# Self attention on full rows: four masked key copies, exponentials two at a time, one shared ring of banks

## The chip, the cores and the metric

The kernel runs on one core of a Trainium2 chip. The metric is the device time of one execution in microseconds (us). Three runs of the kernel before took 1300.69, 1301.03 and 1301.63 us; their median, 1301.03 us, is the time that a change is measured against. One further execution was recorded by the hardware profiler; all rows below come from it. An engine is named as the profile names it: PE (TensorE; PEld are its weight loads), DVE (VectorE), ACT (ScalarE), POOL (GpSimd), SP (SyncE, which here only issues DMAs).

## What is computed

Four layers, each an attention block and a feed-forward block with residuals, on x of 4 batches x 512 tokens x 128 features. The change concerns only the self attention at the head of the last feed-forward block:

```
hn = layernorm(x) * ln1_g + ln1_b
q, k, v = hn @ wq + bq, hn @ wk + bk, hn @ wv + bv      # 16 heads of 8 features
scores = q . k / sqrt(8);  attn = softmax(scores over 512 keys);  o = attn @ v
x = x + (o @ wo + bo)
```

So there are 4 batches x 16 heads, each with a score matrix of 512 x 512. After it come a router, eight experts of which each token uses one, and the output.

## The kernel before: how the work is laid out

The five engines run programs written out ahead, and wait for each other by semaphores. The order on every engine comes from one function, `order` (line 2570). For a stretch of work it takes generators (streams) that each stand for one task, with a list of fractions of the stretch; `weave` (line 128) merges the pieces by their fractions, ties by the position of the stream. All engines merge the same lists, so that they agree on the order. An engine executes its instructions in that order: an instruction that waits holds up what stands behind it.

Self attention works on a group of four heads at a time: group s = 0 to 15 is batch s // 4 and heads 4g to 4g + 3 with g = s % 4. The four heads lie in partitions 0-31, 32-63, 64-95, 96-127, each with 24 rows of head data (q and k are split into parts so that products at the faster fp32r rate lose little), and row 24 for the maximum. The streams of a group are:

- `first` (lines 951, 1405): PE multiplies the rows of the batch by a selection matrix, twice two accumulated products of 128 x 128 on 512 columns, for queries (into `QS`) and keys (into `KS`). ACT copies each out of PSUM; the copy of the keys writes -1 into row 24 by a bias column (`minus`).
- `second` (lines 962, 2015): the raw scores, only for the maxima. For each of four blocks of 128 queries and each pair of heads, PE makes two products of 32 rows into two neighbouring PSUM banks, and one DVE reduction (line 2022) takes the maximum over 2 x 512 keys. There are 8 pairs in a group.
- `maxima` (lines 976, 1418, 2354): PE transposes the maxima (line 980), ACT copies them (line 1421), SP issues four DMAs (line 2357) that write them into row 24 of `QS`.
- `third` (lines 983, 1424): the scores, transposed, now with the maximum subtracted. For each of four blocks of 128 keys and each head one product of 32 rows on 512 queries, and one exponential on ACT (line 1430). There are 16 of each in a group.
- `fourth` (lines 993, 1433): the values. For each block of keys four products, one per head, side by side in column groups of 32, accumulated over the blocks in bank 7. Operands are plain fp32, which takes two instructions each, so 8 instructions form a set. ACT copies bank 7 to `OT` (line 1438) when the fourth set is done.

PSUM has eight banks. `Banks.take` hands out single banks and `take_pair` two neighbours, in rotation; PE waits until the last reader of the bank is done. Before, self attention had banks 0 to 3 for raw pairs and all single products, banks 4 to 6 for the products of `third`, and bank 7 for the values:

```
k = 4 + (4 * c + j) % 3                    # third, line 988
banks.only(range(4), True)                 # hook "self", line 1137
exps = slot[0:8] + [...]                   # 18 places of 512 exponentials, line 252
```

The loop over steps i = 0 to 18 (line 2648) is a software pipeline: step i does `first` of group i, `second` of group i - 1, `maxima` and `third` of group i - 2, `fourth` of group i - 3:

```
streams.append((first(i), [0.03, 0.09]))
streams.append((second(i - 1), [0.01 + 0.122 * n for n in range(8)]))
streams.append((maxima(i - 2), [0.07]))
streams.append((third(i - 2), [0.25 + 0.046 * n for n in range(16)]))
streams.append((fourth(i - 3), [0.0, 0.06, 0.12, 0.18, 0.5]))
```

Some steps have more: the layer norms, value projection and query and key projections of the next batch (`self_norms` in steps 2, 6, 10), the output projection of a finished batch (`tail4` in steps 7, 11, 15), its routing (`route3` in steps 8, 12, 16), the placing of tokens (`place3` in step 14), and in step 0 the `tail` of the block before. Steps 3, 4, 5, 9 and 13 have none of these and are called plain.

Of the kernel before, what the change touches and what calls it, by code (L numbers as in the profile page):

```python
# [8 lines left out]
F32 = mybir.dt.float32  # L9
F32R = mybir.dt.float32r  # L10
# [147 lines left out]
def idle(n):  # L158
    for _ in range(n):
        yield  # L160
# [6 lines left out]
def program(nc, A, out):  # L167
    with ExitStack() as ctx:
        def sb(name, cols, dt=F32):
            return ctx.enter_context(nc.sbuf_tensor(name, [128, cols], dt))  # L170
# [7 lines left out]
        def mm(e, o, l, r, first=True, last=True):  # L178
            return e.matmul(o, l, r, start=first, stop=last, skip_group_check=True)  # L179
# [6 lines left out]
        with nc.sbuf_tensor("CX", [128, 10240], F32) as CXt:  # L186
            CX = CXt
# [4 lines left out]
            RR = RRt  # L192
        RB = sb("RB", 8192)
        S0 = sb("S0", 1280)
        S1 = sb("S1", 1024)
        S2 = sb("S2", 1408)
        STG = sb("STG", 2 * 512, F32R)
# [10 lines left out]
        ident = sb("ident", 128)  # L208
        tri = sb("tri", 128)
        ones = sb("ones", 128)  # L210
        msk = sb("msk", 48)
        rev = sb("rev", 32)
        bias = sb("bias", 8 * 128)
        b1t = sb("b1t", 64)
# [28 lines left out]
        slot = [PT[:, 512 * i:512 * i + 512] for i in range(10)]  # L243


        QN = [[STG[:, 0:512], STG[:, 512:1024]], [QB[:, 3072:3584], QB[:, 3584:4096]]]
        KNv = [[KN[:, 0:512], KN[:, 512:1024]], [KB[:, 3072:3584], KB[:, 3584:4096]]]
        QS = [QB[:, 512 * n:512 * n + 512] for n in range(3)]
        KS = [KB[:, 512 * n:512 * n + 512] for n in range(3)]
        MXs = [KB[:, 4096 + 16 * n:4112 + 16 * n] for n in range(2)]  # L250
        MTs = [KB[:, 4608 + 128 * n:4736 + 128 * n] for n in range(2)]
        exps = slot[0:8] + [MT[:, :], mkb[:, 0:1024].bitcast(F32), mkb[:, 1024:2048].bitcast(F32), S1[:, 512:1024], OC[:, 512:1024]]
        exps += [CX[:, c:c + 512] for c in (1536, 2048, 2560, 4096 + 1536, 4096 + 4864, 4096 + 5376)]
        SELm = RR[:, 6144:8192].rearrange("p (k g n) -> p k g n", k=4, g=4)

        KM = [CX[:, 4096 + 1232 * n:4096 + 1232 * n + 1232].rearrange("p (b r k) -> p b r k", b=4, r=4) for n in range(2)]
# [88 lines left out]
        class Self:  # L345
# [1 line left out]

            vd, scale, ready = 8, r8, "l3s"
            wq, wk, wv, wo = w4[:, 0:128], w4[:, 128:256], w4[:, 256:384], one(w4[:, 384:512])
            bq, bk, minus = cols[:, 17:18], cols[:, 18:19], cols[:, 19:20]  # L350

        a4 = Self()
        units = [(kind, b) for kind in ("l0x", "l0f", "l1x", "l2x", "l2f", "l3x") for b in range(NB)]
# [90 lines left out]
        def qs_free(s):  # L444

            if s >= 3:
                return scored.at("s", s - 3, 3, 3)
            return finT.at(23, 3) if s >= 2 else scored.at(22, 3, 3)

        def ks_free(s):  # L450
            return scored.at("s", s - 3, 3, 3) if s >= 3 else scored.at(23, 3, 3)


        before = {2: 0, 3: 1, 8: 2, 9: 3, 10: 8, 11: 9, 20: 10, 21: 11, 22: 20, 23: 21}
# [32 lines left out]
        def tensor(e, w):  # L487
# [474 lines left out]
            def second(s):  # L962
                Q, K = QS[s % 3], KS[s % 3]
                w.wait_ge(*qact.at("s", s))
                w.wait_ge(*kact.at("s", s))
                for t in range(4):
                    for p2 in range(2):
                        k, frees = banks.take_pair(rmax, "s", s, t, p2)
                        for free in frees:
                            w.wait_ge(*free)  # L970
                        for j in (2 * p2, 2 * p2 + 1):
                            m = mm(e, PS[:, k + j % 2, :], Q[32 * j:32 * j + 32, 128 * t:128 * t + 128], K[32 * j:32 * j + 32, :])
                        m.then_inc(*raw("s", s, t, p2))
                        yield

# [7 lines left out]
            def third(s):  # L983
                Q, K = QS[s % 3], KS[s % 3]
                w.wait_ge(*mq[s % 2].at("s", s))
                for c in range(4):
                    for j in range(4):
                        k = 4 + (4 * c + j) % 3
                        w.wait_ge(*banks.take_at(k, expd, "s", s, c, j))
                        mm(e, PS[:, k, :], K[32 * j:32 * j + 32, 128 * c:128 * c + 128], Q[32 * j:32 * j + 32, :]).then_inc(*scored("s", s, c, j))  # L990
                        yield

            def fourth(s):
                b, g, par = s // 4, s % 4, s // 4 % 2
                vv = V4[par].rearrange("p (c h k) -> p c h k", c=4, h=16)
                w.wait_ge(*banks.take_at(7, ots, "s", b, g))
                w.wait_ge(*vprep.at("s", b))
                for c in range(4):
                    w.wait_ge(*expd.at("s", s, c, 3))
                    for j in range(4):  # L1000
                        m = mm(e, PS[32 * j:32 * j + 32, 7, :], vv[:, c, 4 * g + j, :], exps[eslots.of(weighed, "s", s, c, j)], c == 0, c == 3)
                    m.then_inc(*weighed("s", s, c))
                    for j in range(4):
                        weighed.also("s", s, c, j)
                    yield
                yield

# [125 lines left out]
            def hook(name, places=()):  # L1133
                if name == "banks":
                    banks.only(places)
                elif name == "self":
                    banks.only(range(4), True)
                elif name == "experts3":
                    banks.only(range(8))

# [7 lines left out]
        def scalar(e, w):  # L1148
# [256 lines left out]
            def first(s):  # L1405
                w.wait_ge(*projected.at("s", s))
                w.wait_ge(*qs_free(s))
                e.activation(QS[s % 3], PS[:, banks.of(qact, "s", s), :], ACT.Copy).then_inc(*qact("s", s))
                yield
                w.wait_ge(*kproj.at("s", s))  # L1410
                w.wait_ge(*ks_free(s))
                e.activation(KS[s % 3], PS[:, banks.of(kact, "s", s), :], ACT.Identity, bias=a4.minus, scale=1.0).then_inc(*kact("s", s))
                yield

            def second(s):
# [7 lines left out]

            def third(s):
                for c in range(4):
                    for j in range(4):
                        p, free = eslots.take(weighed, "s", s, c, j)
                        w.wait_ge(*free)
                        w.wait_ge(*scored.at("s", s, c, j))
                        e.activation(exps[p], PS[:, banks.of(expd, "s", s, c, j), :], ACT.Exp, bias=0.0, scale=a4.scale).then_inc(*expd("s", s, c, j))  # L1430
                        yield

            def fourth(s):
# [73 lines left out]
        def vector(e, w):  # L1507
# [507 lines left out]
            def second(s):  # L2015
                w.wait_ge(*(mxT.at("s", s - 2) if s >= 2 else scored.at(23, 3, 3)))
                for t in range(4):
                    for p2 in range(2):
                        k = banks.of(rmax, "s", s, t, p2)
                        w.wait_ge(*raw.at("s", s, t, p2))  # L2020
                        o = MXs[s % 2].rearrange("p (j t) -> p t j", t=4)[:, t, 2 * p2:2 * p2 + 2]
# [4 lines left out]
                yield  # L2026

            def third(s):
                yield from idle(16)

            def fourth(s):
                yield from idle(5)
# [537 lines left out]
        def order(norm, ahead, front, back, tail, prepare, route, capacity, l2_prepare, self_norms, first, second, maxima, third, fourth, tail4,  # L2570
# [74 lines left out]
                hook({21: "l3x1"}.get(i, ""))  # L2645
            weave((back(23), [0.06, 0.31, 0.38, 0.56, 0.63, 0.81, 0.88]), (tail(22), [0.05 * n for n in range(9)]), (self_norms(0), 20))
            hook("self")
            for i in range(19):
                b, g = i // 4, i % 4
                streams = []  # L2650
                if i < 16:
                    streams.append((first(i), [0.03, 0.09]))
                if 1 <= i <= 16:
                    streams.append((second(i - 1), [0.01 + 0.122 * n for n in range(8)]))
                if 2 <= i <= 17:
                    streams.append((maxima(i - 2), [0.07]))
                    streams.append((third(i - 2), [0.25 + 0.046 * n for n in range(16)]))
                if i >= 3:
                    streams.append((fourth(i - 3), [0.0, 0.06, 0.12, 0.18, 0.5]))
                if i == 0:  # L2660
# [139 lines left out]
```

## Time and profile before

| what | value |
|---|---|
| median of three runs | 1301.03 us |
| the profiled execution's own time | 1294.49 us |
| its span, first to last instruction | 1292.7 us |
| granted TensorE clock, mean over the span | 0.79 |
| busy share of the span: PE, PEld, DVE, ACT, POOL | 78%, 41%, 47%, 33%, 16% |
| 15 steps of self attention, from maxima to maxima | 324 us |

A row with a start, a duration and a line is one instruction, or several merged (x8 means eight). A clock of 1.00 is 2.4 GHz, one of 0.50 is 1.2 GHz; values between them are means over a stretch in which both occur. Matmuls overlap in the engine, so that a PE that is busy need not be working at its peak.

### The profile page before, as it was taken

The numbers are of one execution on the slowest core, as the hardware profiler recorded it, in microseconds if no ns is written. First come the engines' busy times: TensorE is split into PE (matmuls) and PEld (weight loads), VectorE is DVE, ScalarE is ACT, GpSimd is POOL, SyncE is SP. The second block draws the span as 40 slices with busy tenths as digits, with TensorE's granted clock in tenths as the row PEclk, the third lists the DMA queues.
The fourth block names the chain that finished last, engine by engine and source line by source line (L and its number), as shares of the span: only waits on it lengthen the run. The fifth ranks groups of instructions, "written<-read, shape, count | busy, mean of one in ns | idle before, by whom it ended". The sixth has DMA issues, their size and how long they took to land.

```text
span 1292.7 us, 14399 instructions
## 1 busy us (share of the span) xinstructions
PE 1007.1 (78%) x5226; PEld 530.4 (41%) x5226; DVE 606.7 (47%) x1598; ACT 431.1 (33%) x863; POOL 203.8 (16%) x200
## 2 busy tenths in 40 slices
PE   4787857877677773957988887699889889988792
PEld 2343534544333332744753333333343343335562
DVE  5345734335454442346334434755665565633431
ACT  2333323322331230112313234246454455453231
POOL 1000234042421111034111001100100000200222
PEclk8889968889776765987789789667776667768986
DMA  9200011121360001110010000000000000000112
GB/s 302 119 1 1 13 54 45 55 73 35 112 203 8 6 4 37 45 53 16 1 39 1 1 1 1 1 1 1 1 1 1 1 1 5 13 17 15 53 58 63
DMA packets 46285, 47.10 MB, mean 36 GB/s; under 512 B 5541, under 2 KB 36285, under 8 KB 45832
## 3 DMA queue, kind: packets, MB, share of 16 engines
q1 hardware_dynamic: 42120, 38.19, 9.5%
q0 software_dynamic: 4096, 7.99, 2.0%
q8 instruction: 43, 0.70, 0.2%
q14 instruction: 26, 0.21, 0.1%
HBM read 28.58 MB, written 17.83 MB: 36 GB/s over the span
## 4 chain that ended last, share of the span: by engine, by line
PE 58%; DVE 18%; issue 9%; ACT 5%; POOL 3%; DMA 3%; SPq 1%; another core or an unknown queue 1%; POOLq 0%; DVEq 0%; ACTq 0%
PE PS L179 51%; DVE KB L1623 3%; DVE KB L2022 3%; PE PS L635 3%; DVE Ht L1527 1%; PE PS L1102 1%; POOL OT L2231 1%; DVE st L1514 1%; ACT CX L1430 1%; POOL d L2305 1%; DMA QB<-KB 1%; DVE OT L1666 1%; SPq L2357 1%; POOL ve L2214 1%
## 5 line engine op out<-in xcount | busy, mean ns | idle before, releaser
L2022 DVE TENSOR_REDUCE KB<-PS 128x2 fp32r<-128x1024 f32 x128 | 154.4, 1223 | 109.2 <-PE PS L179 107.7
L1270 ACT ACTIVATE PT<-PS 77x512 f32<-77x512 f32 x192 | 98.3, 591 | 177.5 <-PE PS L179 172.9
L179 PE MATMUL PS<-CX 32*77 32x512 f32 (+2 forms) x896 | 129.5, 593 | 18.5 <-DVE OT L1666 6.7
L179 PE MATMUL PS<-QB,KB 32*128 32x512 f32 x256 | 117.8, 624 | 17.0 <-DMA QB<-KB 10.0
L2214 POOL TENSOR_TENSOR ve<-ve,nh 128x4 f32<-128x4 f32 x40 | 41.6, 1039 | 543.2 <-DVE ve L1522 541.7
L1623 DVE TENSOR_REDUCE KB<-PS 128x16 fp32r<-128x1232 f32 x48 | 69.1, 1440 | 70.1 <-PE PS L179 70.1
L179 PE MATMUL PS<-RA,RB 128*128 x152 | 89.4, 674 | 10.0 <-issue 3.7
L179 PE MATMUL PS<-KB,QB 32*128 32x512 f32 x256 | 82.5, 621 | 15.6 <-DVE KB L2022 4.5
L179 PEld LDWEIGHTS PS<-QB,KB 32*128 32x128 f32 x256 | 50.8, 233 | 75.8 <-ACT PT L1430 20.5
L179 PEld LDWEIGHTS PS<-CX 32*128 32x128 f32 (+1 forms) x896 | 47.7, 194 | 66.4 <-issue 24.3
L179 PE MATMUL PS<-PT,VB 77*32 77x512 f32 x384 | 58.7, 687 | 14.0 <-DVE KB L1623 9.8
L1430 ACT ACTIVATE PT<-PS 128x512 f32<-128x512 f32 x112 | 59.9, 612 | 28.2 <-PE PS L179 27.9
L179 PEld LDWEIGHTS PS<-KB,QB 32*128 32x128 f32 x256 | 30.8, 229 | 65.4 <-issue 26.0
L179 PE MATMUL PS<-PT,RB 128*32 128x512 f32 x224 | 56.7, 850 | 0.0
L179 PE MATMUL PS<-RB,PT 128*128 128x128 f32 (+2 forms) x352 | 52.6, 314 | 5.0 <-DVE PT L1646 3.7
L179 PE MATMUL PS<-KB 32*77 32x512 f32 x192 | 54.5, 983 | 0.0
L179 PEld LDWEIGHTS PS<-RB,PT 128*128 128x128 f32 (+2 forms) x352 | 49.4, 216 | 11.7 <-issue 5.9
L179 PE MATMUL PS<-HT,S 128*128 128x512 f32 x56 | 44.3, 891 | 11.8 <-DVE KB L1623 7.7
L1430 ACT ACTIVATE CX<-PS 128x512 f32<-128x512 f32 x78 | 42.0, 606 | 29.4 <-PE PS L179 29.2
L1844 DVE TENSOR_TENSOR OT<-OT,PS 128x256 f32<-128x256 f32 x46 | 19.3, 419 | 64.7 <-ACT OT L1325 56.1
L179 PE MATMUL PS<-RA,PT 128*128 (+1 forms) x304 | 43.5, 287 | 7.9 <-issue 2.8
L1325 ACT ACTIVATE OT<-PS 128x256 f32<-128x256 f32 x46 | 17.7, 384 | 82.5 <-PE PS L179 66.3
(295 smaller groups left out, 1714.4 us busy)
## 6 DMA issues: line engine op xcount, KB each, us to landing
RB<-d SPq DMA_DIRECT2D x16, 256.0 KB
o<-CX SPq DMA_DIRECT2D x10, 256.0 KB, 3.2
RA<-in_l_w SPq DMA_DIRECT2D x1, 2304.0 KB, 10.0
d<-OT SPq DMA_DIRECT2D x2, 1024.0 KB, 7.5
RB<-in_l_w SPq DMA_DIRECT2D x1, 2048.0 KB
RA<-in_l_w SPq DMA_DIRECT2D x1, 2048.0 KB, 15.7
d<-OT SPq DMA_DIRECT2D x2, 960.0 KB, 11.6
o<-PT SPq DMA_DIRECT2D x6, 256.0 KB, 2.3
```

What stands on the lines that cost most here:

```text
L179: return e.matmul(o, l, r, start=first, stop=last, skip_group_check=True)
L635: m = e.transpose(PS[:, k, 128 * hg:128 * hg + 128], outputs_at(key, hg)[:, 128 * j:128 * j + 128], ident[:, :])
L1102: m = e.transpose(PS[:, k, 128 * c:128 * c + 128], slot[i % 3][:, 128 * c:128 * c + 128], ident[:, :])
L1270: e.activation(slot[s][0:NK, :], PS[0:NK, 4 + j, :], ACT.Exp, bias=0.0, scale=a.scale).then_inc(*expd(i, r, j))
L1325: e.activation(hid0[i % 3], PS[:, banks.of(d0e, "h", i), 0:256], ACT.Silu).then_inc(*a0e("s", i))
L1430: e.activation(exps[p], PS[:, banks.of(expd, "s", s, c, j), :], ACT.Exp, bias=0.0, scale=a4.scale).then_inc(*expd("s", s, c, j))
L1514: m = e.bn_stats(s6[:, 6 * t:6 * t + 6], src[:, 128 * t:128 * t + 128])
L1527: m = e.tensor_scalar(dst[:, 128 * t:128 * t + 128], src[:, 128 * t:128 * t + 128], s2[:, t, 0:1], inv[:, t:t + 1], ALU.subtract, ALU.mult)
L1623: e.tensor_reduce(o, PS[:, 0:4, 0:308].rearrange("p i (r k) -> p i r k", k=NK), AX, ALU.max).then_inc(*rmax(i, t))
L1844: e.tensor_tensor(P, P, PS[:, banks.of(d0e, "h", i), 256:512], ALU.mult).then_inc(*d0e("h", i))
L2022: e.tensor_reduce(o, PS[:, k:k + 2, :], AX, ALU.max).then_inc(*rmax("s", s, t, p2))
L2214: e.tensor_tensor(ve[:, 8 * par + 4:8 * par + 8], ve[:, 8 * par:8 * par + 4], nh[:, :], ALU.pow).then_inc(*rstd(*key))
```

## The change

Each group now has four copies of its keys, one for each head; a copy holds the keys of its head and zeros in the rows of the three other heads. So the products of `second` and `third` take all 128 rows of the queries. ACT makes the four copies from one PSUM bank, with a column of `msk` as scale (ones in the rows of that head) and another as bias. Scores are made and exponentiated in pairs of heads (j and j + 2) in two neighbouring banks. Banks 0 to 6 are one pool: the pairs of `second` and `third` share the three pairs 0-1, 2-3 and 4-5, and single products get bank 6. There are five places for a pair of exponentials instead of eighteen for one. In the loop, `first` moves to 0.45 and 0.5, the eight pairs of `third` run from 0.4 of one step to 0.4 of the next, and the sets of `fourth` stand between them.

```diff
+        with nc.sbuf_tensor("SR", [128, 1024], F32R) as SRt:
+            SR = SRt
...
-        KNv = [[KN[:, 0:512], KN[:, 512:1024]], [KB[:, 3072:3584], KB[:, 3584:4096]]]
+        KNv = [[KN[:, 0:512], KN[:, 512:1024]], [QB[:, 1536:2048], QB[:, 2048:2560]]]
         QS = [QB[:, 512 * n:512 * n + 512] for n in range(3)]
-        KS = [KB[:, 512 * n:512 * n + 512] for n in range(3)]
-        MXs = [KB[:, 4096 + 16 * n:4112 + 16 * n] for n in range(2)]
-        MTs = [KB[:, 4608 + 128 * n:4736 + 128 * n] for n in range(2)]
-        exps = slot[0:8] + [MT[:, :], mkb[:, 0:1024].bitcast(F32), mkb[:, 1024:2048].bitcast(F32), S1[:, 512:1024], OC[:, 512:1024]]
-        exps += [CX[:, c:c + 512] for c in (1536, 2048, 2560, 4096 + 1536, 4096 + 4864, 4096 + 5376)]
+        KS = [[KB[:, 2048 * n + 512 * m:2048 * n + 512 * m + 512] for m in range(4)] for n in range(3)]
+        MXs = [SR[:, 512 + 16 * n:528 + 16 * n] for n in range(2)]
+        MTs = [SR[:, 544 + 128 * n:672 + 128 * n] for n in range(2)]
+        exps = [PT[:, 1024 * n:1024 * n + 1024] for n in range(4)] + [mkb[:, :].bitcast(F32)]
...
         def qs_free(s):
             if s >= 3:
-                return scored.at("s", s - 3, 3, 3)
+                return scored.at("s", s - 3, 3, 1)
...
@@ second, PE
-                        for j in (2 * p2, 2 * p2 + 1):
-                            m = mm(e, PS[:, k + j % 2, :], Q[32 * j:32 * j + 32, 128 * t:128 * t + 128], K[32 * j:32 * j + 32, :])
+                        for j in (p2, p2 + 2):
+                            m = mm(e, PS[:, k + j // 2, :], Q[:, 128 * t:128 * t + 128], K[j])
@@ third, PE
-                    for j in range(4):
-                        k = 4 + (4 * c + j) % 3
-                        w.wait_ge(*banks.take_at(k, expd, "s", s, c, j))
-                        mm(e, PS[:, k, :], K[32 * j:32 * j + 32, 128 * c:128 * c + 128], Q[32 * j:32 * j + 32, :]).then_inc(*scored("s", s, c, j))
+                    for p2 in range(2):
+                        k, frees = banks.take_pair(expd, "s", s, c, p2)
+                        for free in frees:
+                            w.wait_ge(*free)
+                        for j in (p2, p2 + 2):
+                            m = mm(e, PS[:, k + j // 2, :], K[j][:, 128 * c:128 * c + 128], Q)
+                        m.then_inc(*scored("s", s, c, p2))
                         yield
@@ fourth, PE
-                    w.wait_ge(*expd.at("s", s, c, 3))
+                    w.wait_ge(*expd.at("s", s, c, 1))
...
-                    banks.only(range(4), True)
+                    banks.only(range(7), True)
@@ first, ACT
-                e.activation(KS[s % 3], PS[:, banks.of(kact, "s", s), :], ACT.Identity, bias=a4.minus, scale=1.0).then_inc(*kact("s", s))
+                for n in range(4):
+                    m = e.activation(KS[s % 3][n], PS[:, banks.of(kact, "s", s), :], ACT.Identity, bias=msk[:, 46 + n:47 + n],
+                                     scale=msk[:, 42 + n:43 + n])
+                m.then_inc(*kact("s", s))
@@ third, ACT
-                        e.activation(exps[p], PS[:, banks.of(expd, "s", s, c, j), :], ACT.Exp, bias=0.0, scale=a4.scale).then_inc(*expd("s", s, c, j))
+                        k = banks.of(expd, "s", s, c, p2)
+                        e.activation(exps[p].rearrange("p (a n) -> p a n", a=2), PS[:, k:k + 2, :], ACT.Exp, bias=0.0,
+                                     scale=a4.scale).then_inc(*expd("s", s, c, p2))
@@ order
-                    streams.append((first(i), [0.03, 0.09]))
+                    streams.append((first(i), [0.45, 0.5]))
                 if 1 <= i <= 16:
                     streams.append((second(i - 1), [0.01 + 0.122 * n for n in range(8)]))
                 if 2 <= i <= 17:
                     streams.append((maxima(i - 2), [0.07]))
-                    streams.append((third(i - 2), [0.25 + 0.046 * n for n in range(16)]))
+                    scores[i], values[i] = third(i - 2), fourth(i - 2)
+                    streams.append((islice(scores[i], 5), [0.4 + 0.125 * n for n in range(5)]))
+                    streams.append((islice(values[i], 2), [0.68, 0.93]))
                 if i >= 3:
-                    streams.append((fourth(i - 3), [0.0, 0.06, 0.12, 0.18, 0.5]))
+                    streams.append((scores[i - 1], [0.025 + 0.125 * n for n in range(4)]))
+                    streams.append((values[i - 1], [0.18, 0.43, 0.52]))
```

## Rows read from the trace of the kernel before

**Rows 1.** The page, parts 1 and 2: busy time; the span in 40 slices of 32.3 us.

```profile
PE 1007.1 (78%) x5226; PEld 530.4 (41%) x5226; DVE 606.7 (47%) x1598; ACT 431.1 (33%) x863; POOL 203.8 (16%) x200
...
PE   4787857877677773957988887699889889988792
...
PEclk8889968889776765987789789667776667768986
```

**Rows 2.** Windows: stretch, busy us of PE, PEld, DVE, ACT, POOL, granted clock, DMA.

```profile
828.00:857.00 29.00, 23.66 (x72) 9.66 (x71) 16.68 (x41) 12.67 (x24) 3.30 (x3) 0.51 0.00 1
857.00:892.00 35.00, 32.76 (x139) 11.57 (x138) 19.18 (x16) 19.98 (x40) 0.00 (x0) 0.71 0.00 1
892.00:909.00 17.00, 15.53 (x71) 6.07 (x70) 10.36 (x12) 10.01 (x20) 0.00 (x0) 0.70 0.00 0
...
977.00:995.00 18.00, 17.23 (x70) 5.40 (x69) 10.89 (x17) 10.00 (x20) 0.21 (x1) 0.69 0.01 2
...
1044.50:1069.00 24.50, 21.64 (x101) 10.30 (x97) 13.20 (x24) 11.67 (x22) 0.89 (x1) 0.64 0.00 1
1069.00:1088.00 19.00, 18.23 (x76) 6.43 (x72) 10.14 (x11) 10.00 (x20) 0.00 (x0) 0.68 0.01 1
...
1109.00:1129.00 20.00, 18.45 (x96) 7.71 (x96) 12.95 (x21) 10.25 (x20) 1.27 (x1) 0.84 0.01 1
```

**Rows 3.** Line 980, the transposes of maxima: duration ns min/median/max, first and last start.

```profile
L980 PE MATMUL PS<-ident,KB x16: 276/382/415, 828.0 to 1152.0; 128*16 128x128 f32 x16
```

**Rows 4.** Timeline of the second plain step, PE, then ACT: start, us, work, idle before.

```profile
874.66 0.38 PE L980 MATMUL PS<-ident,KB 128*16 128x128 f32 x1
...
878.87 0.50 PE L179 MATMUL PS<-QB,KB 32*128 32x512 f32 x1
...
887.15 1.94 PE L179 MATMUL PS<-CX,RB 128*32 128x512 f32 x8
889.01 0.79 PE L179 MATMUL PS<-KB,QB 32*128 32x512 f32 x2
...
891.87 0.28 PE L980 MATMUL PS<-ident,KB 128*16 128x128 f32 x1
...
882.76 4.11 ACT L1430 ACTIVATE PT<-PS 128x512 f32<-128x512 f32 x8
```

**Rows 5.** Windows, same columns: one stretch at the full clock, one after self attention.

```profile
907.95:911.50 3.55, 3.55 (x26) 0.97 (x29) 1.97 (x11) 1.55 (x3) 1.02 (x1) 1.00 0.01 1
1180.00:1230.00 50.00, 39.38 (x229) 29.19 (x227) 21.27 (x72) 14.00 (x37) 9.89 (x11) 0.92 0.14 41
```

**Rows 6.** Timeline, all engines, in and just behind the stretch at the full clock.

```profile
908.99 0.71 PE L179 MATMUL PS<-KB,RR 128*128 128x512 f32 x2
...
909.27 0.27 ACT L1421 ACTIVATE KB<-PS 16x128 fp32r<-16x128 f32 x1 [0.61 <-PE PS L980]
...
910.09 0.61 PE L179 MATMUL PS<-PT,RB 128*32 128x512 f32 x3
910.62 0.18 PEld L179 LDWEIGHTS PS<-KB,QB 32*128 32x128 f32 x2 [0.84 <-ACT KB L1412]
910.62 0.50 PE L179 MATMUL PS<-KB,QB 32*128 32x512 f32 x2
...
911.05 1.06 PE L179 MATMUL PS<-PT,RB 128*32 128x512 f32 x8
911.17 1.23 DVE L2022 TENSOR_REDUCE KB<-PS 128x2 fp32r<-128x1024 f32 x1 [1.51 <-PE PS L179]
...
913.06 0.49 PE L179 MATMUL PS<-QB,KB 32*128 32x512 f32 x1 [0.95 <-DMA QB<-KB]
...
913.60 0.60 ACT L1430 ACTIVATE PT<-PS 128x512 f32<-128x512 f32 x1 [3.17 <-PE PS L179]
```

**Rows 7.** Line 1408, 1392: copies of 128x512 with no column, and with two columns.

```profile
L1408 ACT ACTIVATE QB<-PS x16: 597/598/598, 809.4 to 1107.2; 128x512 fp32r<-128x512 f32 x16
...
L1392 ACT ACTIVATE HT<-PS,cols x4: 777/777/777, 792.3 to 1006.1; 128x512 f32<-128x512 f32 x4
```

**Rows 8.** Timeline at the start of the stage: last tail product, first raw pair.

```profile
814.49 1.16 PE L179 MATMUL PS<-S,OC 128*128 128x128 f32 x8 [0.69 <-ACT OC L1281]
...
816.52 0.49 PE L179 MATMUL PS<-KB,QB 32*128 32x512 f32 x2 [0.87 <-DVE X L1698]
```

More of the change, by code:

```diff
@@ L210, in program @@
         ones = sb("ones", 128)
-        msk = sb("msk", 48)
+        msk = sb("msk", 52)
         rev = sb("rev", 32)
@@ L349, in program @@
             wq, wk, wv, wo = w4[:, 0:128], w4[:, 128:256], w4[:, 256:384], one(w4[:, 384:512])
-            bq, bk, minus = cols[:, 17:18], cols[:, 18:19], cols[:, 19:20]
+            bq, bk = cols[:, 17:18], cols[:, 18:19]
         a4 = Self()
@@ L446, in qs_free @@
             if s >= 3:
-                return scored.at("s", s - 3, 3, 3)
+                return scored.at("s", s - 3, 3, 1)
             return finT.at(23, 3) if s >= 2 else scored.at(22, 3, 3)
         def ks_free(s):
-            return scored.at("s", s - 3, 3, 3) if s >= 3 else scored.at(23, 3, 3)
+            return scored.at("s", s - 3, 3, 1) if s >= 3 else scored.at(23, 3, 3)
         before = {2: 0, 3: 1, 8: 2, 9: 3, 10: 8, 11: 9, 20: 10, 21: 11, 22: 20, 23: 21}
@@ L998, in fourth @@
                 for c in range(4):
-                    w.wait_ge(*expd.at("s", s, c, 3))
+                    w.wait_ge(*expd.at("s", s, c, 1))
                     for j in range(4):
-                        m = mm(e, PS[32 * j:32 * j + 32, 7, :], vv[:, c, 4 * g + j, :], exps[eslots.of(weighed, "s", s, c, j)], c == 0, c == 3)
+                        E = exps[eslots.of(weighed, "s", s, c, j % 2)]
+                        m = mm(e, PS[32 * j:32 * j + 32, 7, :], vv[:, c, 4 * g + j, :], E[:, 512 * (j // 2):512 * (j // 2) + 512], c == 0, c == 3)
                     m.then_inc(*weighed("s", s, c))
-                    for j in range(4):
-                        weighed.also("s", s, c, j)
+                    for p2 in range(2):
+                        weighed.also("s", s, c, p2)
                     yield
@@ L1425, in third @@
                 for c in range(4):
-                    for j in range(4):
-                        p, free = eslots.take(weighed, "s", s, c, j)
+                    for p2 in range(2):
+                        p, free = eslots.take(weighed, "s", s, c, p2)
                         w.wait_ge(*free)
-                        w.wait_ge(*scored.at("s", s, c, j))
-                        e.activation(exps[p], PS[:, banks.of(expd, "s", s, c, j), :], ACT.Exp, bias=0.0, scale=a4.scale).then_inc(*expd("s", s, c, j))
+                        w.wait_ge(*scored.at("s", s, c, p2))
+                        k = banks.of(expd, "s", s, c, p2)
+                        e.activation(exps[p].rearrange("p (a n) -> p a n", a=2), PS[:, k:k + 2, :], ACT.Exp, bias=0.0,
+                                     scale=a4.scale).then_inc(*expd("s", s, c, p2))
                         yield
@@ L2020, in second @@
                         w.wait_ge(*raw.at("s", s, t, p2))
-                        o = MXs[s % 2].rearrange("p (j t) -> p t j", t=4)[:, t, 2 * p2:2 * p2 + 2]
+                        o = MXs[s % 2].rearrange("p (h l t) -> p t l h", h=2, l=2)[:, t, p2, :]
                         e.tensor_reduce(o, PS[:, k:k + 2, :], AX, ALU.max).then_inc(*rmax("s", s, t, p2))
@@ L2028, in third @@
             def third(s):
-                yield from idle(16)
+                yield from idle(8)
             def fourth(s):
@@ L2647, in order @@
             hook("self")
+            scores, values = {}, {}
             for i in range(19):
@@ L2722 @@
     rows = lambda v: _np.broadcast_to(v.reshape(1, -1), (128, v.size))
-    msk = _np.zeros((128, 48), _np.float32)
+    msk = _np.zeros((128, 52), _np.float32)
     part = _np.arange(128) % 32
@@ L2728 @@
         msk[:, 36 + n] = part // 16 == n
+    for n in range(4):
+        msk[:, 42 + n] = _np.arange(128) // 32 == n
+        msk[:, 46 + n] = -1.0 * (part == 24) * msk[:, 42 + n]
     sel = _np.zeros((4, 4, 128, 128), _np.float32)
```

## Prediction

> **What bounds the kernel now.** I read the page first: PE is busy 78% of the span, and over the slices of self attention (about 828 to 1152 us) its digits are 8 and 9 while the granted clock stands at 6 and 7 tenths [rows 1]. So the engine is occupied, but for much of the time at 1.2 GHz. Next the windows: two plain steps took 35 us, others 17, 18 and 19, so 89 us for five, 17.8 each; in the first two PE was busy 32.8 of 35 us at a clock of 0.71, DVE only 19.2 and ACT 20.0 [rows 2]. The 16 transposes of maxima run from 828.0 to 1152.0, so 15 steps take 324 us [rows 3]. Fifteen plain steps would take 267; the other 57 us belong to norms, tails, routing and placing. Examples are the 29 us of a step with norms, 24.5 with routing, 20 with a tail [rows 2].
>
> The timeline of a plain step shows three parts [rows 4]. From the transpose at 874.66 to the first score at 878.87, 4.2 us, the maxima travel through ACT, SP and DMA, with some values and products beside them. From there to the value set at 887.15, 8.3 us, scores wait for exponentials (eight in 4.11 us, 0.49 apart) and bound the step by ACT. The last 4.7 us to the next transpose at 891.87 are values, a raw pair and first products, mostly at the low clock (that set takes 1.94 us, one at the full clock 1.06 [rows 6]).
>
> **The change part by part.** All durations are first at the full clock, from a stretch with clock 1.00 [rows 5] and the instructions in it [rows 6].
>
> *Products.* Two products of 32 rows in different row groups start together and end after 0.50 us. Two of 128 x 128 in sequence take 0.71, so the second adds 0.21 [rows 6]. A pair released by a wait thus costs 0.71 (S below). Behind a value set, a raw pair ended 0.42 after it (910.70 to 911.12); with the second product 0.63 (R). A set behind products takes 1.00 (909.70 to 910.70), one on its own 1.06 (V) [rows 6].
>
> By a rule of the Trainium skill ("TensorE: Matmul & The Clock Gate", Part 3, packing small matmuls), products in distinct row groups run at once, four of them measured 3.07 times faster, so the change gives up a gain. The trace agrees for raw pairs and not for scores, which wait singly for ACT. By the rule the 32 products lose about 4.6 us a step (32 x 0.21 x 2/3), my estimate, 68 us in 15 steps; by my sum six pairs on the path lose 0.21 each, 19 us.
>
> *Exponentials.* A copy of 128 columns takes 0.27 us, one of 512 takes 0.60 [rows 6, 7]: 0.33 for 384 columns, so 512 more add 0.44. A pair takes 1.04 and the next can start 0.94 after it began, as 0.49 follows 0.60 now. Eight pairs occupy 7.5 us instead of 7.9.
>
> *Key copies.* Four instead of one, each with two columns: 0.78 us [rows 7], the next about 0.68 later, so 2.82 in a row on ACT. The order on ACT is: queries' copy (0.45), key copies (0.5), copy of the values (0.52), second exponential pair (0.525). On PE, value set 0 (0.68) waits for just that pair; behind it stand all later pairs.
>
> *Banks.* Raw and score pairs alternate over three pairs of banks, so a score pair reuses the bank of the raw pair three places before, and waits for its reduction (1.23, [rows 6]). Both first products use bank 6, so the keys' product waits for the queries' copy (0.60). The exponentials' five places are free in time: each is reused five pairs later, behind its value set.
>
> *The chain of a plain step.* From the end of the second exponential pair (e1) to the next one, with 0.05 for each handover (PE 913.55 to ACT 913.60 [rows 6]): value set 0, 1.1; raw pair 0.63; reduction 1.28; score pair 0.76; value set 1.0; so 4.8. Raw 0.63, reduction 1.28, score 0.76, value set 1.0: 8.4. Raw 0.63, reduction 1.28: 10.4. The maxima need 3.8 from ACT's copy (909.27) to the released score (913.06) [rows 6]; their copy stands behind an exponential that ends at 6.9, so the next score is released at 10.6 and not at 10.4. Score 0.7, value set 1.0, first product 0.63, queries' copy 0.65, keys' product 0.76, key copies 2.87, of the values' copy 0.45, exponential pair 1.04: 18.6 us. PE works on 9.4 of them, and idles some 3 us before e1 because only three pairs stand ahead of the set that waits.
>
> *The clock.* PE's 9.4 us are at the full clock. Now, at 0.71, they would be 13.2 (+3.8). In a stretch behind self attention, nearly all products on 128 rows, PE was busy only 39.4 of 50 us and the clock was 0.92 [rows 5]. It is the row nearest to what the changed steps do, and I take its 0.92, +0.8: 19.4 us, 1.6 over 17.8, and 24 us in 15 steps. The bounds are 1.00 (18.6) and 0.71 (22.4).
>
> By the Trainium skill ("TensorE: Matmul & The Clock Gate", the section on why this matters for kernels) the clock follows how continuously matmuls are issued. That speaks against this change: steps busy 94% of the time would gain nothing from wide rows. The trace has them at 0.71, so I do not follow it, but keep it as a rival.
>
> *The other steps.* The 57 us beyond plain steps: three of norms, where DVE's chain and the projections through bank 6 lengthen the same path, I put at 8 each (11 now in the step of 29); three tails at 4.5, because their single products queue for one bank (2 to 3 now); three of routing at 3, since DVE's small instructions at 0.45 to 0.62 fall into PE's wait for ACT (6 to 7 now); placing 2. Together 48, a gain of 8; these are estimates, and I allow -20 to +15.
>
> *Start and end.* The first keys are now made behind the tail of the block before. The first raw pair started at 816.52, right behind that tail, whose last product ended at 815.65 [rows 8]; now product, copy, product and key copies stand between, 0.63 + 0.65 + 0.76 + 2.87 = 4.9, so about +4.5. At the end, the last group's 8 pairs and 4 sets take as long as now (about 17 us): nothing.
>
> *Sum.* 24 - 8 + 4.5 = +20. The profiled execution (1294.49, span 1292.7) lies 6.5 below the median, and I add the difference to the median: 1321.
>
> **Rivals.**
>
> 1. *The key copies' wait hides* (faster). Against the forecast DVE or PE has slack enough that value set 0 is reached only when e1 is done; then 3 us fall out of each step: 15.6, at 0.92 about 16.4, 1.4 below now: -21 - 8 + 4.5, so about 1276. For it: DVE and ACT are busy only 55% of plain steps [rows 2], and the 8 us of scores now run beside raw pairs. Against: the order puts just five pairs' work between the copies and the set. It decides where PE has more than 3.7 us of work or other waits between the keys' product and that set.
> 2. *The floor* (much faster). PE's own work is 16 pairs at 0.43, four sets, the first products and the transpose, 12.5; at 0.92, 13.6. If waits hide entirely: 15 x -4.2 - 8 + 4.5, so 1234. For it: nothing bounds a step in total. Against: three pairs of banks for 16 pairs, each out for 1.0 to 1.3 us.
> 3. *The clock stays where it is* (slower still), as by the page's rule, or because PE's 3 us wait brings the low level each time: 22.4 a step, 4.6 over now: +69 - 8 + 4.5, about 1366. For it: the clock falls in steps in which PE waits, 0.51 in the step of 29 us [rows 2]. Against: the 0.92 [rows 5].
> 4. *A draw.* A plain step of 18.0 with the gain of the other steps: within 2.6 us of 1301.
>
> **How the numbers follow.** Forecast 1321, chance 0.42. Rivals: the wait hides 0.30, the floor 0.10, the clock stays 0.10, a draw 0.08. Faster by over 0.2% (2.6 us, about what a measurement of this kernel can tell): 0.40. Within: 0.08. Slower: 0.52. The forecast's own range is 1303 to 1350: the clock between 1.00 and 0.80, the other steps within their bounds. The range over all cases goes down to 1258, which takes in the first rival with a chain 1 us shorter, and up to 1350; it leaves out the floor and the stuck clock, 2 in 10.
>
> **What would show it.** Right: plain steps of 18.5 to 20 us from transpose to transpose; PE idle about 3 us before value set 0, ended by an exponential that came behind four key copies; the keys' product waiting for the queries' copy; a granted clock of 0.85 or more; score pairs released by DVE. Wrong: plain steps under 17 us (the wait hides, or pairs follow each other faster than 0.7 us), a clock near 0.7, or other steps that change by more than 20 us in all. What would upset the whole: full-row products that take longer than 0.21 each at the full clock.

## The result and the profile after

The changed kernel takes 1331.53 us (median of 10 runs; the kernel before beside it 1303.20 us, also 10 runs): 1.021 times as long, 95% interval 1.018 to 1.024. **It is slower**; the forecast was +20 us within a range of 1303 to 1350 us, measured are +28.

The page of the kernel after, parts 1 and 2, answers to [rows 1]; the two rows of part 5 (busy us, mean ns of one) are the new operations of ACT:

```profile
PE 994.3 (75%) x5226; PEld 554.3 (42%) x5226; DVE 606.3 (46%) x1598; ACT 460.5 (35%) x783; POOL 204.0 (15%) x200
...
PE   4787857877667765948988877778778778787882
...
PEclk8788879899786766967788888799988999899987
...
L1441 ACT ACTIVATE PT<-PS 128x1024 f32<-128x1024 f32 x103 | 105.0, 1028 | 93.4 <-PE PS L179 93.4
...
L1420 ACT ACTIVATE KB<-PS,msk 128x512 fp32r<-128x512 f32 x64 | 44.6, 777 | 17.5 <-PE PS L179 17.5
```

Over self attention PE's digits fell from 8 and 9 to 7 and 8, and the clock's rose from 6 and 7 to 8 and 9: PE works at a higher clock and waits more. An exponential pair takes 1.03 us and a key copy 0.78, as forecast (1.04 and 0.78). Line 983 is line 980 of before [rows 3], so the steps can be laid side by side:

```profile
L983 PE MATMUL PS<-ident,SR x16: 270/271/380, 836.8 to 1188.7; 128*16 128x128 f32 x16
```

The span grew by 37.8 us (1292.7 to 1330.5): 8.8 ahead of the first transpose, 27.9 in the 15 steps (324.0 to 351.9), 1.1 behind the last. Of the 8.8, 6.9 arose in unchanged code: a memset that DVE does as self attention is prepared stood at 806.0 and now at 812.9, and over the runs of this study it stands anywhere from 805.6 to 814.9. So stages are compared below, not spans; without the 6.9 the change costs 31 us in the profiled execution.

Windows of after, columns as in [rows 2]: two plain steps, the second step of norms, all 15 steps:

```profile
865.80:884.60 18.80, 14.29 (x70) 6.76 (x69) 9.44 (x9) 11.99 (x15) 0.00 (x0) 1.00 0.01 1
884.60:904.90 20.30, 15.97 (x72) 7.39 (x70) 9.59 (x9) 11.99 (x15) 0.00 (x0) 0.92 0.01 2
...
925.00:954.10 29.10, 20.14 (x86) 9.00 (x85) 16.95 (x41) 13.93 (x18) 3.31 (x3) 0.94 0.00 1
...
836.80:1188.70 351.90, 272.96 (x1229) 137.86 (x1229) 191.38 (x338) 185.55 (x234) 24.77 (x23) 0.90 0.01 2
```

The five plain steps take 18.9, 20.2, 20.1, 20.0 and 19.9 us, 19.84 on average (17.86 before). The timeline shows why. Its first three rows are the start of the stage (last tail product, first raw pair, first transpose); then come one row of a value set in the plain step at clock 1.00, and PE and ACT in the next plain step, from 884.63 to 904.87:

```profile
820.40 1.16 PE L179 MATMUL PS<-S,OC 128*128 128x128 f32 x8 [0.69 <-ACT OC L1288]
...
826.32 3.56 PE L179 MATMUL PS<-KB,QB 128*128 128x512 f32 x8 [2.88 <-ACT KB L1420]
...
836.85 0.38 PE L983 MATMUL PS<-ident,SR 128*16 128x128 f32 x1 [1.46 <-DVE SR L2034]
...
878.90 0.62 PE L179 MATMUL PS<-mkb,RB 128*32 128x512 f32 x1
...
884.63 0.27 PE L983 MATMUL PS<-ident,SR 128*16 128x128 f32 x1
...
892.67 0.73 PE L179 MATMUL PS<-QB,RR 128*128 128x512 f32 x2 [0.22 <-ACT QB L1415]
...
894.17 0.61 PE L179 MATMUL PS<-QB,KB 128*128 128x512 f32 x2
897.78 1.94 PE L179 MATMUL PS<-PT,RB 128*32 128x512 f32 x8 [2.99 <-ACT PT L1441]
899.64 1.22 PE L179 MATMUL PS<-KB,QB 128*128 128x512 f32 x2
...
902.18 0.73 PE L179 MATMUL PS<-QB,KB 128*128 128x512 f32 x2 [0.22 <-DVE SR L2034]
...
904.87 0.27 PE L983 MATMUL PS<-ident,SR 128*16 128x128 f32 x1
...
893.45 2.79 ACT L1420 ACTIVATE KB<-PS,msk 128x512 fp32r<-128x512 f32 x4 [0.82 <-PE PS L179]
896.11 0.61 ACT L1450 ACTIVATE OT<-PS 128x512 f32<-128x512 f32 x1
896.59 1.96 ACT L1441 ACTIVATE PT<-PS 128x1024 f32<-128x1024 f32 x2
```

ACT makes four key copies in a row (893.45 to 896.24), then the values' copy, then two exponential pairs. PE has ended its last score pair at 894.78 and stands for 2.99 us until the first of these two, the group's second pair, is done. And the set it then runs takes 1.94 us, the duration at the low clock; the same set one step earlier ran at the full clock (two halves of 0.62 and 0.59, four products each at once). From that set to the next transpose it is 5.73 us in the step at clock 1.00 (878.90 to 884.63) and 7.09 in this one: the 1.36 us lie all behind the wait. The two waits of 0.22 are the ones the prediction names: the keys' product for the queries' copy, and a score pair for a reduction.

The waits of PE in the 15 steps (waited for, us in total, times, longest):

```profile
PE PS L179 <- ACT PT L1441: 14.8, 5, 3.0
...
PE PS L179 <- ACT mkb L1441: 8.8, 3, 3.0
PE PS L179 <- ACT KB L1420: 7.2, 3, 2.4
PE PS L932 <- ACT KB L1420: 6.8, 3, 2.4
```

The rows of line 1441 are the wait for an exponential pair: eight of them, 23.6 us in all, in the five plain steps, two steps with routing and the one with placing. The last row is the three steps of norms, whose projections (line 932) want bank 6 while four key copies are read out of it; the row above it is the three steps with a tail, whose single products queue in the same way. So PE stands behind the copies in 14 of the 15 steps, 37.6 us in all.

### The profile page after: what moved, and what is told of

The parts are those of the page before. It is cut to its first block, busy times and chain, and to the rows that moved or that the text cites. A ratio compares the mean times of both kernels' runs of the same rounds, so it can differ in the third digit from the quotient of the medians.

```text
span 1330.5 us, 14347 instructions
## 1 busy us (share of the span) xinstructions
PE 994.3 (75%) x5226; PEld 554.3 (42%) x5226; DVE 606.3 (46%) x1598; ACT 460.5 (35%) x783; POOL 204.0 (15%) x200
## 4 chain that ended last, share of the span: by engine, by line
PE 55%; DVE 17%; issue 10%; ACT 8%; POOL 3%; DMA 3%; another core or an unknown queue 2%; SPq 1%; POOLq 0%; DVEq 0%; ACTq 0%
PE PS L179 48%; DVE SR L2034 3%; DVE KB L1635 3%; ACT KB L1420 3%; PE PS L638 2%; DVE st L1526 1%; PE PS L1109 1%; POOL OT L2243 1%; ACT PT L1441 1%; DVE Ht L1539 1%; POOL d L2317 1%; POOL ve L2226 1%; SPq L2369 1%; DMA QB<-SR 1%
## 5 line engine op out<-in xcount | busy, mean ns | idle before, releaser
L2034 DVE TENSOR_REDUCE SR<-PS 128x2 fp32r<-128x1024 f32 x128 | 154.5, 1222 | 119.6 <-PE PS L179 118.8
L1441 ACT ACTIVATE PT<-PS 128x1024 f32<-128x1024 f32 x103 | 105.0, 1028 | 93.4 <-PE PS L179 93.4
L179 PE MATMUL PS<-QB,KB 128*128 128x512 f32 x256 | 93.5, 451 | 18.4 <-DVE SR L2034 10.1
L179 PE MATMUL PS<-KB,QB 128*128 128x512 f32 x256 | 98.9, 474 | 6.4 <-ACT KB L1420 3.4
L179 PE MATMUL PS<-PT,RB 128*32 128x512 f32 x412 | 76.6, 678 | 23.7 <-ACT PT L1441 14.9
L179 PEld LDWEIGHTS PS<-QB,KB 128*128 128x128 f32 x256 | 49.2, 209 | 53.4 <-DVE SR L2034 18.8
L179 PEld LDWEIGHTS PS<-KB,QB 128*128 128x128 f32 x256 | 47.6, 214 | 56.0 <-issue 40.3
L179 PE MATMUL PS<-HT,S 128*128 128x512 f32 x56 | 41.3, 836 | 21.0 <-DVE KB L1635 7.9
L1420 ACT ACTIVATE KB<-PS,msk 128x512 fp32r<-128x512 f32 x64 | 44.6, 777 | 17.5 <-PE PS L179 17.5
```

Of the source, the lines that this page charges most:

```text
L1420: m = e.activation(KS[s % 3][n], PS[:, banks.of(kact, "s", s), :], ACT.Identity, bias=msk[:, 46 + n:47 + n], scale=msk[:, 42 + n:43 + n])
L1441: e.activation(exps[p].rearrange("p (a n) -> p a n", a=2), PS[:, k:k + 2, :], ACT.Exp, bias=0.0, scale=a4.scale).then_inc(*expd("s", s, c, ...
```

## The experiments

Each is the kernel after with one edit, or a variant of a variant, as told. Whole times stand beside the kernel before on the same chip; one without an interval is a single run.

**Four more copies, unread** (x1). Does the wait grow with the copies?

```diff
+        spare = [S0[:, 512:1024], OC[:, 512:1024], MT[:, :], QB[:, 2560:3072]]
...
-                for n in range(4):
-                    m = e.activation(KS[s % 3][n], PS[:, banks.of(kact, "s", s), :], ACT.Identity, bias=msk[:, 46 + n:47 + n],
-                                     scale=msk[:, 42 + n:43 + n])
+                for n, K in enumerate(KS[s % 3] + spare):
+                    m = e.activation(K, PS[:, banks.of(kact, "s", s), :], ACT.Identity, bias=msk[:, 46 + n % 4:47 + n % 4],
+                                     scale=msk[:, 42 + n % 4:43 + n % 4])
```

> The changed kernel with eight key copies a group instead of four (the other four go to places that nobody reads). Theory (the row of key copies on ACT stands in the path of every step, ahead of the exponential that value set 0 waits for): each plain step grows by about 4 x 0.67 = 2.7 us, from 19.8 to 22.5 or a little more (clock), and the idle time of PE ahead of value set 0 from 3.0 to 5.7; the 15 steps take some 390 us instead of 352. Rival (the copies lie beside other work, and the path is bound by the shared banks): plain steps within 0.5 us of 19.8. Rival (the width of the products is what costs): the same, no change.

1375.01 us (before: 1298.47); plain steps 23.26 us, clock 0.86 over the 15 steps. ACT and PE in one plain step:

```profile
899.15 2.79 ACT L1421 ACTIVATE KB<-PS,msk 128x512 fp32r<-128x512 f32 x4 [0.82 <-PE PS L179]
901.82 0.79 ACT L1421 ACTIVATE S<-PS,msk 128x512 f32<-128x512 f32 x1
...
906.16 1.94 PE L179 MATMUL PS<-PT,RB 128*32 128x512 f32 x8 [5.67 <-ACT PT L1442]
```

PE's wait went from 2.99 to 5.67 us, by the 2.68 that four copies take; the step grew by 3.4. The copies lie on the path in full. What exceeds them goes with the clock, 0.85 to 0.93 in the plain steps here and 0.91 to 1.00 in those of after.

**The same copies, spread** (x2). In the five plain steps alone, copies 1 to 3 move behind the next exponentials; no work is added or taken away.

```diff
+                    if n < 3 and s in (3, 4, 5, 9, 13):
+                        yield
-                    streams.append((first(i), [0.45, 0.5]))
+                    streams.append((first(i), [0.45, 0.5, 0.64, 0.77, 0.89]))
```

> The changed kernel, where in the five plain steps 3, 4, 5, 9 and 13 only the first key copy stays at 0.5 on ACT and the three others stand alone behind later exponentials (0.64, 0.77, 0.89); all other steps as they are. The work is the same. Theory (what costs is that the copies stand in a row ahead of the exponential that value set 0 waits for): these steps fall by 2.0 us or a little more, from 19.8 to 17.0 to 18.0, the others stay within 0.5. Rival (ACT's work as such binds, or the banks): plain steps stay at 19.5 or more.

1315.19 us (before: 1293.09). The plain steps fell to 16.91 us; of the ten others, nine kept their length within 1.6 us and the tenth took 4 more, where at most 0.5 was expected. A plain step's window, that tenth step's, and the set that had waited in a plain step:

```profile
858.90:875.80 16.90, 14.41 (x72) 6.83 (x70) 9.55 (x9) 11.88 (x15) 0.00 (x0) 1.00 0.01 1
...
1060.31:1088.99 28.68, 23.88 (x98) 12.66 (x97) 14.66 (x34) 13.35 (x17) 1.02 (x1) 0.76 0.00 1
```

```profile
886.86 1.06 PE L179 MATMUL PS<-PT,RB 128*32 128x512 f32 x8 [1.00 <-ACT PT L1443]
```

The wait is 1.00 us, the set 1.06, the clock 1.00. Place alone is worth 2.9 us a plain step: 2.0 of wait, and the clock that a long wait lost. The tenth step has routing; it ran at 0.76 here and at 0.93 in after, with the same waits of PE within 0.3 us. Why the clock differed was not found. In the ten other steps the copies stayed as they are; spreading them there was not tried.

**One copy by ACT, four masked copies by DVE out of SBUF** (x3).

```diff
@@ first, ACT
-                for n in range(4):
-                    m = e.activation(KS[s % 3][n], PS[:, banks.of(kact, "s", s), :], ACT.Identity, bias=msk[:, 46 + n:47 + n],
-                                     scale=msk[:, 42 + n:43 + n])
-                m.then_inc(*kact("s", s))
+                e.activation(KF, PS[:, banks.of(kact, "s", s), :], ACT.Identity, bias=cols[:, 19:20], scale=1.0).then_inc(*kact("s", s))
@@ first, DVE
+                for n in range(4):
+                    m = e.tensor_scalar(KS[s % 3][n], KF.bitcast(F32), msk[:, 42 + n:43 + n], None, ALU.mult)
+                m.then_inc(*ksplit("s", s))
@@ order
-                    streams.append((first(i), [0.45, 0.5]))
+                    streams.append((first(i), [0.45, 0.5, 0.63]))
```

> The changed kernel with one copy of the keys on ACT (as before the change), and the four masked copies made from it by DVE in SBUF at 0.63, behind a raw pair. Theory: ACT's row falls from 2.8 to 0.7 us, so value set 0 is released 2.1 us sooner, and the clock drops behind the wait become rarer: plain steps 17.0 to 17.8, PE idle ahead of value set 0 about 0.9, the 15 steps some 35 us shorter than 352, the whole near 1295. Rival (banks bind, or DVE's row takes the place of ACT's): plain steps 19 or more, the whole above 1320.

1287.72 us, ratio to before 0.994 (0.991 to 0.997); plain steps 16.82 us, a little under the 17.0 expected, the 15 steps 312.2 at a clock of 0.95. Timeline, DVE and PE:

```profile
890.14 1.66 DVE L2029 TENSOR_SCALAR KB<-QB,msk 128x512 fp32r<-128x512 f32 x4
...
890.31 1.06 PE L179 MATMUL PS<-PT,RB 128*32 128x512 f32 x8 [0.89 <-ACT PT L1441]
```

Four copies cost DVE 1.66 us and lie beside other work; PE waits 0.89. This edit alone turns the loss into a small gain, so the copies on ACT are what made the change slower.

**The same order, 32 rows** (x4). The order and the copies of after, but each product of raw and score pairs on its 32 rows alone: what did the full rows give?

```diff
-                            m = mm(e, PS[:, k + j // 2, :], K[j][:, 128 * c:128 * c + 128], Q)
+                            m = mm(e, PS[:, k + j // 2, :], K[j][32 * j:32 * j + 32, 128 * c:128 * c + 128], Q[32 * j:32 * j + 32, :])
...
-                            m = mm(e, PS[:, k + j // 2, :], Q[:, 128 * t:128 * t + 128], K[j])
+                            m = mm(e, PS[:, k + j // 2, :], Q[32 * j:32 * j + 32, 128 * t:128 * t + 128], K[j][32 * j:32 * j + 32, :])
```

> The changed kernel with every product of raw maxima and scores on the 32 rows of its head again (the four copies are still made, the order is the new one). It tells the clock apart from the order. If the wide rows hold the clock: the granted clock over the 15 steps falls from 0.90 to 0.75 or less, PE's 9.4 us of path take longer (+2) but each pair is 0.21 shorter (-1.3), so plain steps 20 to 21.5. If the clock does not depend on the rows: clock still near 0.90 and plain steps near 18.5, so the wide products were a cost alone.

1362.68 us (before: 1298.47); plain steps 23.21 us (20 to 21.5 expected), the clock 0.63 over the 15 steps. Windows of a plain step and of all 15:

```profile
879.69:903.34 23.65, 18.20 (x73) 5.18 (x70) 9.52 (x8) 11.99 (x15) 0.00 (x0) 0.50 0.00 1
...
829.98:1215.21 385.23, 290.95 (x1228) 105.28 (x1228) 191.26 (x338) 185.99 (x234) 25.18 (x23) 0.63 0.01 2
```

PE is busy 77% of this step and 79% of the one of after at 884.60, with waits of 3.22 and 2.99 us before value set 0, and the clock is 0.50 here and 0.92 there. So the full rows hold the clock, by more than I had expected.

**Full rows in the old order** (x5). Of the change, only the full rows and ACT's four copies: keys at 0.09, single scores in banks 4 to 6, single exponentials in 14 places.

```diff
+                        k = 4 + (4 * c + j) % 3
+                        w.wait_ge(*banks.take_at(k, expd, "s", s, c, j))
+                        mm(e, PS[:, k, :], K[j][:, 128 * c:128 * c + 128], Q).then_inc(*scored("s", s, c, j))
...
-                    banks.only(range(7), True)
+                    banks.only(range(4), True)
...
-                    streams.append((first(i), [0.45, 0.5]))
+                    streams.append((first(i), [0.03, 0.09]))
...
+                    streams.append((third(i - 2), [0.25 + 0.046 * n for n in range(16)]))
+                    streams.append((islice(values[i], 2), [0.7, 0.9]))
+                    streams.append((values[i - 1], [0.06, 0.15, 0.3]))
```

> Wide products and four key copies in nearly the order of before: first products at 0.03 and 0.09, so that ACT copies the keys while it waits for the maxima's DMA; single exponentials in banks 4 to 6, raw pairs in banks 0 to 3; 14 places of exponentials, so that value sets 0 and 1 stand at 0.7 and 0.9 of their own step and 2, 3 at the start of the next. Theory (the wide rows pay, and the new order gave the gain back): clock 0.9 or more, plain steps 4.2 + 9.0 + 2.0 = 15 to 16.5 us against 17.8 before, the whole 1265 to 1285. Rival (wide products cost more than the clock returns, whatever the order): plain steps 18 or more, the whole at 1303 or above.

1293.09 us, ratio 0.995 (0.991 to 0.998), but plain steps of 18.53 us: **a miss by over 2 us**, on the rival's side (18 or more), and a whole above the 1265 to 1285 expected. I had taken the copies for hidden ahead of the scores. They are not; PE and ACT:

```profile
890.49 0.73 PE L179 MATMUL PS<-KB,QB 128*128 128x512 f32 x2 [2.88 <-ACT KB L1417]
...
887.65 2.78 ACT L1417 ACTIVATE KB<-PS,msk 128x512 fp32r<-128x512 f32 x4 [0.21 <-PE PS L179]
```

The next raw pair needs the bank that the keys' product was written to, and four copies read it for 2.78 us. The wait has another place and another name, and the same size.

**The old order with DVE's copies** (x6). x5 with ACT's and DVE's part of x3, and with 13 places for exponentials instead of 14.

```diff
-                    streams.append((first(i), [0.03, 0.09]))
+                    streams.append((first(i), [0.03, 0.09, 0.1]))
...
-                    streams.append((values[i - 1], [0.06, 0.15, 0.3]))
+                    streams.append((values[i - 1], [0.06, 0.15, 0.2]))
```

> The kernel with wide products in nearly the order of before, and now one key copy on ACT and four masked ones by DVE in SBUF, as in the run of the changed kernel with DVE's copies; the values' copy at 0.2, 13 places of exponentials. In its predecessor PE sat idle 2.9 us a step behind a raw pair whose bank the four key copies held. Theory: that wait falls to 0.3 or less, plain steps from 18.5 to 15.5 to 16.5, the 15 steps from 317 to 275 to 290, the whole 1255 to 1275. Rival (the wait for the maxima's DMA ends last anyway, so that the raw pair's wait only hid it): plain steps 17.5 to 18.5, the whole 1285 or more.

**1267.82 us, ratio 0.981 (0.976 to 0.985): below both kernels.** Windows of a plain step and of the 15 steps, and the only two waits over 0.3 us in a plain step:

```profile
872.58:888.33 15.75, 14.10 (x73) 6.78 (x70) 11.25 (x12) 10.52 (x20) 0.00 (x0) 1.00 0.01 2
...
831.88:1128.89 297.01, 249.58 (x1238) 128.61 (x1236) 212.31 (x394) 169.86 (x315) 24.81 (x23) 0.97 0.01 3
```

```profile
874.09 0.73 PE L179 MATMUL PS<-KB,QB 128*128 128x512 f32 x2 [0.78 <-ACT QB L1418]
...
876.70 0.50 PE L179 MATMUL PS<-QB,KB 128*128 128x512 f32 x1 [0.87 <-DMA QB<-SR]
```

The bank is held for one copy of 0.69 us now. Plain steps take 15.79 us, as expected; the 15 steps take 297 where I expected 275 to 290, because the ten other steps still have 60 us beyond plain ones (56 before).

**The values' copy ahead of the queries' copy** (x8): x3 with one fraction changed.

```diff
-                    streams.append((values[i - 1], [0.18, 0.43, 0.52]))
+                    streams.append((values[i - 1], [0.18, 0.43, 0.44]))
```

> The changed kernel with DVE's masked copies, and the copy of the values (OT) moved on ACT from 0.52 to 0.44, ahead of the queries' copy, where ACT waits for PE anyway. Theory: half a microsecond less ahead of the exponential that value set 0 waits for: plain steps from 16.8 to 16.3 or 16.4, the 15 steps 5 to 8 us shorter than 312, the whole 5 to 8 us below 1288. Rival (by now DVE's reductions and the maxima's DMA set the step): within 0.1 us a step, no change of the whole that can be measured.

1286.41 us, ratio 0.994 (0.991 to 0.997). Plain steps went from 16.82 to 16.46, since the wait before value set 0 is 0.41 instead of 0.89. The 15 steps took 311.6 after 312.2: what five plain steps gained the ten others lost, and the whole is that of x3. The 5 to 8 us expected of it did not come.

**x6 on 32 rows** (x9). The edit of x4 in the order of x6: what are the full rows worth where the waits are short?

```diff
-                        mm(e, PS[:, k, :], K[j][:, 128 * c:128 * c + 128], Q).then_inc(*scored("s", s, c, j))
+                        mm(e, PS[:, k, :], K[j][32 * j:32 * j + 32, 128 * c:128 * c + 128], Q[32 * j:32 * j + 32, :]).then_inc(*scored("s", s, c, j))
```

> The kernel of x6 with the products of raw and score pairs on 32 rows again; everything else (DVE's key copies, 13 places, the order) is as in x6, whose plain steps took 15.8 us at a clock of 0.97 and whose whole was 0.981 of the kernel before. Theory (full-row products pay through the granted clock alone, so they pay where PE bounds the step and the rows are all that differs): the clock over the 15 steps falls to 0.65 to 0.75, plain steps take 17 to 18.5 us, and the whole comes out between 0.99 and 1.02 of the kernel before. Rival (x6's gain is one of order and of places for exponentials, and full rows add nothing there, since two products of 32 rows run beside each other and PE waits for ACT and DVE anyway): plain steps 15.2 to 16 us, the whole 0.975 to 0.985 of the kernel before, whatever the clock.

1341.26 us, ratio 1.034 (1.027 to 1.040). Windows of a plain step and of the 15 steps; PE's last value set in that step:

```profile
888.23:907.35 19.12, 16.64 (x73) 5.54 (x69) 11.20 (x12) 10.38 (x20) 0.00 (x0) 0.67 0.00 1
...
840.48:1199.60 359.12, 310.86 (x1238) 124.58 (x1237) 212.45 (x394) 169.63 (x315) 24.68 (x23) 0.64 0.01 2
```

```profile
905.49 1.94 PE L179 MATMUL PS<-PT,RB 128*32 128x512 f32 x8
```

The theory's sign and clock, but not its size: plain steps of 19.39 us (17 to 18.5 expected), the whole above its range. The full rows are worth 62 us in the 15 steps (359.1 less 297.0). At the full clock the narrow pair is the quicker one (0.50 against 0.71, [rows 6]); most of x9's step runs at the low clock, where the pair takes 0.79 [rows 4], and sets and projections that have nothing to do with its rows run at half speed beside it (this set takes 1.94 us, those of x6 1.07). Why x9 is slower than the kernel before, which has narrow rows too, was not pursued: four DVE copies more, 13 places for exponentials instead of 19 (the kernel's lists count 19, not eighteen), and the values' places all differ.

## Why the prediction was right, and where its sums were off

The direction was forecast for the reason that the runs show. By its steps:

- **The wait before value set 0** ("PE idles some 3 us before e1"): right. 2.99 us in after; 5.67 with the copies doubled; 1.00 with the same copies spread; 0.89 with the copies on DVE. The four copies took 2.79 us, 2.82 were forecast.
- **The chain of 18.6 us at the full clock**: right within 0.3. The one plain step that ran at clock 1.00 took 18.88. The chain's terms as written add up to 18.7.
- **The clock's level**: right. 0.85 or more was named, and 0.92 taken; four plain steps show 0.92 and 0.91, one 1.00, all 15 steps 0.90. That it came so close is in part luck: the stretch that 0.92 was read from has other work, and with the same full rows the level moved with the wait, 0.86 over the 15 steps of x1, 0.95 in x3 and 0.97 in x6. By the Trainium skill ("TensorE: Matmul & The Clock Gate", "Why this matters for your kernels") the loop nest decides the clock: it stays high where matmuls come back to back. The pair x6 and x9 doesn't agree: PE is busy 84% of the 15 steps at 0.97 and 87% at 0.64, and only the rows differ. The measurement decides: rows count as well.
- **The clock's price**: a little too small, and by another mechanism. The forecast multiplied PE's 9.4 us on the chain by 1/0.92, +0.8. But the low clock is not spread over the step: it comes behind the 2.99 us wait, where everything PE does is on the chain, and costs 1.07 to 1.36 in four plain steps, 0.96 on the average of five. With the chain's 0.28 that makes 19.84 us a step, +30 us in 15 steps instead of +24. The same page of the Trainium skill, in "HAM oscillation — how this bites in real kernels", has a kernel whose PE waits in each tile and starts the next one at the low clock. Here the low clock followed the wait in four plain steps of five, in one of them only behind a set at the full clock.
- **The other steps**: off by 6 us. 54 us lie beyond plain ones (56 before, read as 57), forecast 48. Norms took 9.1 to 9.3 each (8), tails 4.4 (4.5), placing 0.9 (2). The norms' and tails' waits behind bank 6 (2.0 to 2.4 us a step) come in place of the wait for an exponential pair, so they are no term beside it; why norms took over 1 us more than forecast was not traced. The three steps with routing took 12.4 in sum (9): 8.9, 4.8 and -1.2. The first two do the same work with the same waits of PE within 0.3 us, and differ by 4.05 us with the clock, which had no term here:

```profile
978.40:1007.10 28.70, 23.89 (x98) 12.64 (x97) 14.68 (x34) 13.36 (x17) 1.02 (x1) 0.76 0.00 0
...
1080.55:1105.20 24.65, 19.50 (x98) 10.06 (x97) 14.37 (x34) 13.36 (x17) 1.02 (x1) 0.93 0.00 1
```

- **The start**: +1.9, forecast +4.5. From the last tail product to the first raw pair it is 5.92 us (820.40 to 826.32) instead of 2.03 [rows 8], so +3.9. That part was near: the forecast's terms give 4.9 less the 0.87 that were there, 4.0, and not 4.5. What I had left out are two gains: without the early `first` among them the tail's products end 1.0 sooner, and eight raw pairs to the transpose take 10.5 us instead of 11.5. The end, put at nothing, took 1.1 more.

In sum +30 - 2 + 2 + 1 = +31, which is the profiled difference without the 6.9 us from ahead of the stage; +20 was forecast.

**The rivals.** The hidden wait was priced at 16.4 us a plain step: with the copies elsewhere plain steps come near it in number (x2: 16.91, x3: 16.82), but with 0.9 to 1.0 us of wait left and at clock 1.00, where the rival had no wait and 0.92. The floor of 13.6 was reached by no run; x6 came to 15.8. The stuck clock is what x4 shows, where rows and wait are both bad. The draw needed a plain step of 18.0. A slip that changes nothing: 32 x 0.21 x 2/3 is 4.5, not 4.6.

## What to carry to other kernels

Full rows for small contractions can be worth the extra operand copies when PE is busy at a low granted clock: leave the order alone, change only the rows, and read the clock of the stage. The copies are then the thing to place: a burst on one engine holds its PSUM bank (2.78 us in x5) and everything queued behind it, so copy once out of PSUM and make the variants from SBUF on an engine with idle time. And a wait of PE is priced with the slow work behind it, which lies on the path as the wait does.

## What the runs showed of the hardware, unexpected

- The same wait of 2.99 us was followed by a set at the full clock in one plain step (0.62 and 0.59 at 878.90) and by one at the low clock in the next (1.94 at 897.78).
- Two steps of the same work differ by 4.05 us with the clock alone seen to differ, 28.70 us at 0.76 and 24.65 at 0.93 (after, the first two steps with routing).
- Narrow rows and a wait of 3 us together give a whole step at 0.50 (x4); narrow rows in the order before give 0.71 [rows 2], full rows with the wait 0.92.
- Four masked copies of 128x512 out of SBUF take DVE 1.66 us, 0.42 each; ACT needs 2.79 for four out of PSUM, and one more adds 0.67.
